# One-hot tiles of a message-passing stage: four per-partition comparisons in place of one two-operand comparison

**Profile.** The page is one execution under the profiler, slowest core; times in us unless marked ns, Lnnn a source line. Parts: engine busy times, 40 slices in busy tenths (PEclk is TensorE's granted clock), DMA queues, the critical chain, the costliest instruction groups (busy, mean ns, idle before and its releaser), DMA issues. The chain is left out here.

```text
span 808.2 us, 14595 instructions
## 1 busy us (share of the span) xinstructions
PE 776.4 (96%) x4564; PEld 672.5 (83%) x4565; DVE 519.8 (64%) x893; ACT 454.1 (56%) x805; POOL 454.7 (56%) x389
## 2 busy tenths in 40 slices
PE   4899999999999999999999989999999997999998
PEld 3678888888888888888888878888888886999998
DVE  4358755566655666665556567777787886856654
ACT  2444555544555544555544467777677675846662
POOL 1577777777777777777777435555444454200000
PEclk9899999999999999999999989999999998999999
DMA  7889999999999999999999977666565553013101
GB/s 215 236 267 348 339 331 327 329 338 345 330 342 323 329 336 342 328 344 327 325 331 342 345 258 248 218 227 239 205 211 209 208 185 106 1 28 103 53 26 33
DMA packets 66463, 201.50 MB, mean 249 GB/s; under 512 B 9842, under 2 KB 17586, under 8 KB 66434
## 3 DMA queue, kind: packets, MB, share of 16 engines
q1 hardware_dynamic: 40298, 118.13, 41.2%
q0 software_dynamic: 25024, 81.94, 30.7%
q10 hardware_dynamic: 1112, 1.06, 0.5%
HBM read 155.95 MB, written 45.14 MB: 249 GB/s over the span
## 5 line engine op out<-in xcount | busy, mean ns | idle before, releaser
L120 POOL DMA_INDIRECT pre<-table_dst,idx x157 | 173.5, 1105 | 49.6 <-issue 47.3
L462 POOL DMA_INDIRECT from_src<-table_src,idx x157 | 159.4, 1015 | 47.9 <-issue 47.3
L383 POOL TENSOR_TENSOR hvT_lo<-hv,hvT_hi 128x1024 fp32r<-128x1024 f32 x40 | 99.2, 2482 | 109.4 <-ACT hvT_hi L378 109.4
L646 PE MATMUL p_h<-eaT_hi,w_hi 128*128 128x512 f32 (+1 forms) x320 | 136.0, 425 | 1.7 <-DVE eaT_lo L555 1.7
L646 PE MATMUL p_h<-eaT_hi,w_lo 128*128 128x512 f32 (+1 forms) x320 | 126.4, 395 | 0.0
L646 PE MATMUL p_h<-eaT_lo,w_hi 128*128 128x512 f32 (+1 forms) x320 | 125.9, 393 | 0.0
L579 DVE TENSOR_TENSOR pre<-pre,from_src 128x512 f32<-128x512 f32 (+1 forms) x157 | 99.3, 693 | 34.4 <-DMA from_src<-table_src,idx 34.2
L598 DVE TENSOR_TENSOR h_lo<-h_full,h_hi 128x512 fp32r<-128x512 f32 (+1 forms) x80 | 54.2, 680 | 97.8 <-ACT h_full L525 97.5
L657 PEld LDWEIGHTS p_h<-ident,pre 128*128 128x128 f32 x628 | 77.4, 140 | 21.7 <-issue 1.0
L657 PE MATMUL p_h<-ident,pre 128*128 128x128 f32 x628 | 92.9, 272 | 0.2 <-DVE pre L579 0.2
L524 ACT ACTIVATE h_hi<-p_h 128x512 fp32r<-128x512 f32 (+1 forms) x78 | 45.9, 589 | 80.1 <-PE p_h L657 80.1
(11 more groups left out here) (237 smaller groups left out, 1695.7 us busy)
## 6 DMA issues: line engine op xcount, KB each, us to landing
h_val<-hv_st SPq DMA_DIRECT2D x40, 512.0 KB, 4.7
z_gate<-zg_st SPq DMA_DIRECT2D x40, 512.0 KB, 7.7
hv<-h_val SPq DMA_DIRECT2D x40, 512.0 KB, 4.4
gate<-z_gate SPq DMA_DIRECT2D x40, 512.0 KB, 3.4
ea<-in_edge_attr_dram SPq DMA_DIRECT2D x39, 512.0 KB, 7.0
raw<-in_L_ffn_W_dram SPq DMA_DIRECT2D x16, 512.0 KB, 4.6
pre<-table_dst,idx POOLq DMA_INDIRECT x157, 6.3
from_src<-table_src,idx POOLq DMA_INDIRECT x157, 5.9
```

The source lines that it names most:

```text
L120: pool.indirect_dma_start(pre[b][0:n, t, :], None, table_dst, bass.IndirectOffsetOnAxis(ap=idx[b][0:n, t:t + 1], axis=0)).then_inc(got_dst ...
L383: nc.gpsimd.tensor_tensor(hvT_hl[b % 2][1][:], hv[b][:], hvT_hl[b % 2][0][:], ALU.subtract).then_inc(hv_lo, 1)
L462: pool.indirect_dma_start(from_src[b][0:n, t, :], None, table_src, bass.IndirectOffsetOnAxis(ap=idx[b][0:n, T + t:T + t + 1], axis=0)).the ...
L646: last = nc.tensor.matmul(p_h1[c][:, 0:w], w1_hl[wp][:, k, c * P:(c + 1) * P], eaT_hl[par][dp][:, k, 0:w], start=n == 0, stop=alone and n ...
```

**Starting point.**

| | before |
|---|---|
| time, median of 3 | 812.1 us |
| profiled execution, its time | 810.18 us |
| its span | 808.2 us |
| TensorE busy | 776.4 us (96%) |
| VectorE busy | 519.8 us (64%) |
| ScalarE busy | 454.1 us (56%) |
| GpSimd busy | 454.7 us (56%) |
| VectorE one-hot instructions | 44 |
| shortest / median / longest of them | 279 / 671 / 2902 ns |

**Task.**

```python
gate = sigmoid(_bn(silu(h @ W1f + b1f) @ W2f + b2f, g_int, beta_int))
msg = gate * (silu(h @ W1m + b1m) @ W2m + b2m)
agg = jax.ops.segment_sum(msg, dst, num_segments=N)
return relu(x + _bn(agg, g_bn, beta_bn))
```

**Patch.** Where one `tensor_tensor` compared the node numbers of a block, repeated four times, with the destination numbers of four edge tiles, each repeated 125 times (128x500 elements, two tensors read from SBUF), four `tensor_scalar` now compare the same 125 node numbers with one number a partition each (128x125 elements, one tensor and one column).

```diff
                         for n in range(NT):
                             with dve.If_ne(flags[n], 0):
-                                ids = node_id[0:rows, n * TP:(n + 1) * TP].rearrange(
-                                    "p (a n) -> p a n", a=1).broadcast_to((rows, nt, TP))
-                                dsts = idx_num[0:rows, bass.ds(g, 1), 0:nt].rearrange(
-                                    "p a t -> p t a").broadcast_to((rows, nt, TP))
-                                nc.vector.tensor_tensor(onehot[par][0:rows, 0:nt, n * TP:(n + 1) * TP], ids, dsts,
-                                                        ALU.is_equal)
+                                for t in range(nt):
+                                    dst_t = idx_num[0:rows, bass.ds(g, 1), t:t + 1].rearrange("p a t -> p (a t)")
+                                    nc.vector.tensor_scalar(onehot[par][0:rows, t, n * TP:(n + 1) * TP],
+                                                            node_id[0:rows, n * TP:(n + 1) * TP], dst_t, None,
+                                                            ALU.is_equal)
```

**Outcome.** Run time went up by 3.5%.

The changed kernel takes 841.39 us (median of 4 runs, 840.1 to 842.58) against 812.27 us; the ratio is 1.0354, with a 95% interval of 1.0334 to 1.0375. The profiled execution has a span of 840.3 us, where that of the kernel before had 808.2. The two executions that were profiled lie 32.4 us apart (842.58 and 810.18 us), the medians 29.1 us.

What follows compares the result with a forecast made beforehand. The prediction took TensorE to bound the message stage, with 4.0 us of waits for VectorE that would all go: 812.1 - 4.0 = 808.1 us; it predicted 808.2 us, range 806.5 to 813.

Steps and rivals of the forecast that it cites:

- What bounded the stage before: Message stage: TensorE bounds it, idle for VectorE only before aggregating matmuls in two-block groups, five times, 4.0 us in all.
- with no second tensor stream they should not be held by GpSimd: One-hot comparisons: without the second tensor operand GpSimd does not hold them, so all 4.0 us of TensorE waits go.
- the row: Profile row of a tensor_scalar with per-partition numbers, 410 ns for 256 columns, taken as the new comparisons' plain rate.
- The duration: One-hot comparisons: about 0.27 us for 125 columns, four at most 1.1 us, two blocks 2.2 us.
- VectorE's idle time: One-block groups: idle before the message parts, about 0.6 us, said to absorb up to 0.4 us of longer VectorE work.
- The way to the other side: Fast-form comparisons meet GpSimd in nearly every group, half a microsecond late in some 20: about 820 us; slower, chance 0.17.

**Why the prediction was wrong.**

**The main cause.** VectorE's four comparisons need the way to SBUF that GpSimd uses too. They are four claims on it in place of one, and the last of them starts 0.58 us after the first. In the kernel before, GpSimd's subtraction started 0.4 to 0.54 us after the single comparison in most groups, too late to hold it and too early for four. One of the four is then held until GpSimd's 2.4 us are over, VectorE comes late to the message parts, and from there on it meets GpSimd in nearly every group (38 of 39): an ordinary group takes 5.27 us instead of 4.63. With the same four instructions, only with the input laid out as five rows of 25 so that input and output are not cut alike, no comparison is held and the kernel takes 808.03 us instead of 841.39. The held form is worth those 33.4 us.

**What bounded the stage before: right but for small waits.** TensorE was said to wait for VectorE five times, only in groups of two blocks, 4.0 us in all. Four of the five are such groups; the fifth, at 669.80 us, follows a single comparison that GpSimd held (1207 ns in place of 671). Up to the end of the stage there was a sixth, and one before the transposes:

```profile
PE p_agg L958 <- DVE msg L898: 4.9, 6, 0.9
...
PE p_msg L946 <- DVE msgT L879: 0.5, 1, 0.5
```

With the same four comparisons, but input and output cut unlike, 1.3 us of these 5.4 us were left, and the kernel took 808.03 us, 4.2 us less than the kernel before (812.28) and 0.2 us from the 808.2 forecast for the change. The gain was there; the change as made could not have it.

**The step that failed: "with no second tensor stream they should not be held by GpSimd".** The forecast took it that an instruction with one tensor input goes free. The comparisons were held up to 2441 ns. One input from SBUF is not enough to be free: the same instruction was held with a constant (2439 ns), and free with its input in PSUM (349 ns at most) or cut unlike its output (345 ns at most). What is held is a form that runs faster, 274 against 333 ns for 125 columns, by 59 ns; one column more or less costs 1.05 ns (671 - 278 ns over 375 columns in two-operand comparisons), so halving the columns to be stepped through would save 65 ns. That fits a form that takes two columns at a time.

The Trainium skill describes it, in VectorE: DVE Perf Modes, section Mode 2×_2P: an instruction with one tensor input reads it through both ports when input and output are in SBUF and their outermost dimensions are both even, or odd and equal; 125 and 125 qualify, 5 and 125 do not. The runs agree (274 ns and held, 333 ns and free). In SBUF — State Buffer, section Who interferes with whom, the Trainium skill says that an instruction in such a form contends with GpSimd, and that one with a single SBUF input outside it does not; both agree here, with the 2441 and the 345 ns.

**How the row misled.** The forecast took the new comparison to run at the plain rate, one column at a time, and read that rate off another tensor_scalar of the kernel before: 410 ns for 256 columns with two numbers a partition, beside 0.67 us for 500 columns with two operands. The fit was by chance. With a constant 125 columns take 217 ns, with one number 274: a number costs 57 ns. At two columns a step, two numbers and 256 columns give 217 - 65 + 2 x 57 + 134 = 400 ns, near the 410 measured; at one column a step they would give about 534. So that row already showed the fast form, with the price of two numbers on it. A tensor_scalar of 512 columns with a constant (mean 458 ns, median 418) showed the same form without them: 217 - 65 + 268 = 420. This is worked out, not tried by itself.

**The duration: right by chance, and not enough.** About 0.27 us was forecast for 125 columns, and 274 ns measured. But it was weighed against VectorE's idle time, not against the start of GpSimd's instruction. With a constant, 217 ns each, four were through in 0.62 us and the kernel took 818.2 us; with one number they needed 0.85 us, and it took 841.39.

**The way to the other side: right mechanism, size too small.** The forecast had also said what would happen if the comparisons ran in a fast form that needs GpSimd's way: the last of four, issued some 0.5 us after the first, meets GpSimd in nearly every group. It was priced at about 820 us, half a microsecond in some 20 groups. Measured was 19.0 us in the first 37 groups, 0.64 us in an ordinary one and in nearly all of them, also where the kernel before had never been held. So the half microsecond was near, and the count of 20 groups too small. Once late, VectorE does not get far enough ahead of GpSimd again: at most 0.50 us in a group that was held, where 0.58 is needed, and in 25 of the 38 held groups GpSimd was at work before the first comparison. A further 8.7 us, for which the forecast had no term, came in the last three groups, where three GpSimd instructions in a row held three comparisons in turn (6.73 us for the four) and the granted clock was 0.58 in 690 to 704 us.

**Cutting into four.** This was not weighed as a cost of its own, apart from the form. Four pieces with two tensor operands, as the single comparison had, took 836.21 us: 23.9 us come with the cut, with no change of form. The gain came only where the scalar operand went with a form that GpSimd did not hold.

**What to carry to other kernels.**

Before an instruction on VectorE is cut or changed in form, look at what GpSimd starts just behind it: one instruction that has started keeps its way to SBUF, four pieces can be stopped in the middle, and a single SBUF input does not protect them. Where holding is the danger, the slower form can be the better one; here 59 ns more a comparison, by a layout in which input and output are cut unlike, saved 33.4 us. The rate of an instruction is not to be read from one row of another with other operands: compare durations at two sizes and the same number of scalar operands.

**What the runs showed of the hardware.**

- Reading one number a partition costs 57 ns an instruction (274 against 217 ns, both 128x125, SBUF).
- The fast form is taken with an odd count of 125 columns, and its gain there is 59 ns (333 against 274 ns).
- From PSUM the same comparison takes 339 ns, from SBUF in the plain form 333 ns.
- One GpSimd instruction holds one comparison: with three of them in a row, 685.27 to 692.33 us, three comparisons took 1879, 2441 and 2375 ns, and one came through at each change.
- The other way round, two-operand pieces kept it from GpSimd in 7 of 39 groups; behind one set of four its subtraction took 3.11 us, behind a set of eight 4.00 us, where it takes 2.4.
